# Moving the self-loop product of a graph layer from the preparation into the main pass, with each tile's messages begun earlier

## The edit

The stage that computed `base` is taken out of `prepare`, with its transposes, products, copies, additions and store. Its edge work is done for two turns at a time, the table's parts get two buffers, x three, and the subtraction on `w_sb` is VectorE's. The bias goes into the self-loop weight itself: the table's row has a column of ones, and the weight matrix is made to suit it. In the main pass each tile loads its rows of x and of the table, TensorE turns the three parts with six bfloat16 matmuls, ScalarE copies, TensorE multiplies by `slT`, and VectorE adds x. A tile's steps begin one period after its own and not two; its messages stand at steps 10, 12, 16 and 19, after 17(t+1)+9 chunks are added, where it was 17(t+2)-3, and the flag's check of the lists follows that bound. The remaining steps are moved, the output bias `bo` is loaded ahead of the 42 kept tiles.

```diff
-BACK = 2
+BACK = 1
 TAIL = 4
+SLACK = 9
...
-    base = nc.dram_tensor("base", (NP, D), F32, kind="Internal").ap()
...
-            for n, ahead in enumerate((3, 0)):
+            for n, ahead in enumerate((CPT - SLACK, 0)):
...
-            def add_x(i, k):
-
-                pool.wait_ge(own_copied, i * TPT + k + 1)
-                pool.wait_ge(xb_ok, i * TPT + k + 1)
-                nc.gpsimd.tensor_tensor(own[:, i % 2, k, :], own[:, i % 2, k, :], xb[:, k, :], ALU.add).then_inc(own_ok, 1)
-
-            for i in range(TURNS):
-                for k in range(TPT):
-                    if i:
-                        add_x(i - 1, k)
-
-                        pool.wait_ge(own_ok, (i - 1) * TPT + k + 1)
-                    if k == 0:
-                        pool.wait_ge(x_in[i % XR], (i // XR + 1) * 16)
-                    nc.gpsimd.tensor_tensor(xb[:, k, :], x_t[:, i % XR, k, :], slb[:, :], ALU.add).then_inc(xb_ok, 1)
-                if i == TURNS // 2:
-
-                    pool.wait_ge(rel_in, 16 * (DH + 1))
-                    pool.wait_ge(ones_col, 2)
-                    for h in range(DH):
-                        nc.gpsimd.tensor_tensor(w_sb[:, h, :, 0:D], w_sb[:, h, :, 0:D], w_last[:, :, :], ALU.subtract).then_inc(rel_ok, 1)
-                if i == 0:
-                    nc.gpsimd.memset(acc[:, :, :], 0.0).then_inc(acc_ok, 1)
-            for k in range(TPT):
-                add_x(TURNS - 1, k)
+            nc.gpsimd.memset(acc[:, :, :], 0.0).then_inc(acc_ok, 1)
...
+            def own_weights():
+
+                for h in range(DH):
+                    dve.wait_ge(sl_ps, h + 1)
+                    nc.vector.tensor_copy(slT[:, h, :], p_sl[:, h, 0:D]).then_inc(sl_ok, 1)
+                dve.wait_ge(sl_ps, DH + 1)
+                dve.wait_ge(sl_ok, DH)
+                nc.vector.tensor_tensor(slT[:, :, :], slT[:, :, :], p_sl[:, 0:1, 0:D].to_broadcast((P, DH, D)), ALU.subtract).then_inc(sl_ok, 1)
...
                 dve.wait_ge(x_in[i % XR], (i // XR + 1) * 16)
                 for k in range(TPT):
-                    nc.vector.bn_stats(stats[:, k, :], x_t[:, i % XR, k, :]).then_inc(stats_ok, 1)
+                    e = nc.vector.bn_stats(stats[:, k, :], x_t[:, i % XR, k, :])
+                e.then_inc(stats_ok, 1)
+                if i == 1:
+                    own_weights()
+                if i < EDGE_TURNS:
+                    edge_turn(i)
+                dve.wait_ge(stats_ok, i + 1)
                 for k in range(TPT):
...
+                if i == EDGE_TURNS:
+                    judge()
+                    temperature()
+                if FOLD_AT <= i < FOLD_AT + DH:
+                    h = i - FOLD_AT
+                    if h == 0:
+                        dve.wait_ge(rel_in, 16 * (DH + 1))
+                        dve.wait_ge(ones_col, 2)
+                    nc.vector.tensor_tensor(w_sb[:, h, :, 0:D], w_sb[:, h, :, 0:D], w_last[:, :, :], ALU.subtract).then_inc(rel_ok, 1)
...
-            def own_product(i, k):
-                n = i * TPT + k
-                pe.wait_ge(hT_ok, n + 1)
-                if n >= 2:
-
-                    pe.wait_ge(own_copied, n - 1)
-                for h in range(DH):
-                    last = nc.tensor.matmul(p_own[:, n % 2, 0:D], hT[:, n % 2, h, :], slT[:, h, :], start=(h == 0), stop=(h == DH - 1))
-                last.then_inc(own_ps, 1)
...
-    S_DEG, S_XS, S_STATS, S_AGGR, S_VAR, S_STD, S_RSTD, S_XN = 14, 15, 16, 17, 18, 19, 21, 22
-    S_XT, S_XTC, S_LG, S_ADD, S_MIN, S_EXP = 23, 24, 26, 28, 29, 30
-    S_INV, S_REAL, S_SW, S_SUM, S_TOK, S_SWT, S_SWTC, S_OUT = 35, 36, 37, 39, 43, 47, 48, 50
-    STEPS = 3 * CPT
-    MSG = (1, 4, 7, 11)
+    S_HT, S_HTC, S_OWN, S_OWNADD = 3, 4, 6, 7
+    MSG = (10, 12, 16, 19)
+    S_DEG, S_XS, S_STATS, S_AGGR, S_VAR, S_STD, S_RSTD, S_XN = 22, 23, 24, 25, 26, 27, 29, 30
+    S_XT, S_XTC, S_LG, S_ADD, S_MIN, S_EXP = 31, 32, 34, 36, 37, 38
+    S_INV, S_REAL, S_SW, S_SUM, S_TOK, S_SWT, S_SWTC, S_OUT = 43, 44, 45, 47, 48, 55, 56, 57
+    S_CLEAR = 25
+    STEPS = 4 * CPT
...
-    def load_base(sp, i, k):
+    def load_own(sp, i, k):
         t = i * TPT + k
         behind(sp, xs_ok, t - TPT + 1)
-        sp.dma_start(bs[:, k, :], base[bass.ds(t * P, P), :]).then_inc(bs_in[k], 16)
+        sp.dma_start(bs[:, k, :], x[bass.ds(t * P, P), :]).then_inc(bs_in[k], 16)
+        sp.dma_start(hrow[:, k, :], table[bass.ds(t * P, P), :]).then_inc(bs_in[k], 16)
...
+        if n == S_OWNADD:
+            dve.wait_ge(own_ps, t + 1)
+            nc.vector.tensor_tensor(bs[:, k, :], p_x[:, 0:D], bs[:, k, :], ALU.add).then_inc(own_ok, 1)
...
+        if n == S_HT:
+            pe.wait_ge(bs_in[k], i * 32 + 32)
+
+            behind(pe, xT_ok, t if general else t - 1)
+            behind(pe, own_ok, t)
+            for h in range(DH):
+                for a in range(PARTS):
+                    e = nc.tensor.matmul(p_x[:, h * P:(h + 1) * P], hrow[:, k, a * D + h * P:a * D + (h + 1) * P], ident_bf[:, :],
+                                         start=(a == 0), stop=(a == PARTS - 1))
+            e.then_inc(hT_ps, 1)
+        if n == S_OWN:
+            pe.wait_ge(hT_ok, t + 1)
+            for h in range(DH):
+                e = nc.tensor.matmul(p_x[:, 0:D], hT[:, h, :], slT[:, h, :], start=(h == 0), stop=(h == DH - 1))
+            e.then_inc(own_ps, 1)
         if n == S_XT:
             behind(pe, xT_ok, t)
+            pe.wait_ge(own_ok, (t + 1 if general else min(t + 2, TILES)) if isinstance(t, int) else t + 1 if general else t + 2)
...
-                        done = CPT * (t + BACK) - 3
+                        done = CPT * (t + BACK) + SLACK
...
-                            if off == 0 and c in MSG:
-                                messages(turn_, at_, MSG.index(c))
-                            tile_pe(pe, turn_ * TPT + at_, at_, off + c)
+                            if off + c in MSG:
+                                messages(turn_, at_, MSG.index(off + c))
+                            tile_pe(pe, turn_, at_, off + c)
```

More of the change, by code:

```diff
@@ L146, in prepare @@
     rest = sb(scope, "p_rest", [P, TPT, D - 1])
[L147 to L150, removed]
+    parts = sb(scope, "p_parts", [P, 2, TPT, TW], BF16)
     stats = sb(scope, "p_stats", [P, TPT, 6])
@@ L156, in prepare @@
     slw = sb(scope, "p_slw", [P, DH, D])
[L157 to L160, removed]
+    pick = sb(scope, "p_pick", [P, P])
+    raw = sb(scope, "p_raw", [MC, 4, 2, P], I32)
+    rows = sb(scope, "p_rows", [MC, 2, 4, 2, P])
     key = sb(scope, "p_key", [MC, 2, 2, P])
-    junk = sb(scope, "p_junk", [MC, P])
+    place = sb(scope, "p_place", [MC, 2, P])
+    junk = sb(scope, "p_junk", [MC, 2, P])
     ends = sb(scope, "p_ends", [MC, 3, TURNS])
@@ L198, in prepare @@
     hn_ok = sem("hn_ok")
[L199 to L205, removed]
+    table_out = [sem(f"table_out{b}") for b in range(2)]
     hi_ok = sem("hi_ok")
@@ L209, in prepare @@
     lo_ok = sem("lo_ok")
-    base_out = [sem(f"base_out{b}") for b in range(2)]
-    raw_in = [sem(f"raw_in{b}") for b in range(2)]
+    raw_in = sem("raw_in")
     rows_ok = sem("rows_ok")
+    order_ok = sem("order_ok")
     ends_ok = sem("ends_ok")
@@ L260, in store_table @@
             def store_table(i):
                 sp.wait_ge(lo_ok, i + 1)
[L262 to L266, removed]
+                sp.dma_start(nodes(table, i), parts[:, i % 2, :, :]).then_inc(table_out[i % 2], 16)
             load_x(0)
             load_edges(0)
-            load_edges(1)
+            load_x(1)
@@ L311, in _ @@
             nc.gpsimd.memset(ident[:, :], 0.0)
+            nc.gpsimd.memset(pick[:, :], 0.0)
             nc.gpsimd.memset(most[:, :], 0.0)
-            nc.gpsimd.memset(parts[:, :, D - 1:TW:D], 0.0)
+            nc.gpsimd.memset(parts[:, :, :, D - 1:TW:D], 0.0)
             nc.gpsimd.memset(w_sb[:, :, :, D:MW], 0.0)
@@ L377, in edge_turn @@
                     dve.wait_ge(cols_ps, e - 1)
[L378 to L383, removed]
+                start = rows[:, b, 0, :, 0:1]
+                nc.vector.tensor_tensor(place[:, :, :], rows[:, b, 0, :, :], start.to_broadcast((MC, 2, P)), ALU.subtract).then_inc(loc_ok, 1)
+                nc.vector.tensor_tensor(junk[:, :, :], rows[:, b, 0, :, :], rows[:, b, 3, :, :], ALU.subtract).then_inc(order_ok, 1)
+                nc.vector.tensor_copy(ends[:, 1, 2 * e:2 * e + 2], rows[:, b, 0, :, 0])
+                nc.vector.tensor_copy(ends[:, 2, 2 * e:2 * e + 2], rows[:, b, 0, :, P - 1]).then_inc(ends_ok, 1)
                 dve.wait_ge(loc_ok, e + 1)
-                nc.vector.scalar_tensor_tensor(out=key[:, b, 0, :], in0=rows[:, b, 1, :], scalar=float(LOC), in1=key[:, b, 1, :],
+                nc.vector.scalar_tensor_tensor(out=key[:, b, :, :], in0=rows[:, b, 1, :, :], scalar=float(LOC), in1=place[:, :, :],
                                                op0=ALU.mult, op1=ALU.add).then_inc(key_ok, 1)
+                dve.wait_ge(order_ok, e + 1)
```

(124 more changed lines are left out.)

167 lines of the change are left out of this document (76 added, 91 removed).

## The program it belongs to

```python
def _L0_gnn_ref(h, weight, sl_w, sl_b, edge_index, edge_type, num_nodes):
    src, dst = (edge_index[0], edge_index[1])
    hW = jnp.einsum('nd,rde->rne', h, weight)
    msg = hW[edge_type, src]
    m = jax.ops.segment_sum(msg, dst, num_segments=num_nodes)
    deg = jax.ops.segment_sum(jnp.ones_like(dst, dtype=h.dtype), dst, num_segments=num_nodes)
    deg = jnp.maximum(deg, 1.0)[:, None]
    return h @ sl_w.T + sl_b + m / deg
...
x = x + _L0_gnn_ref(_layernorm(x, axis=-1), ...)
x = x + _L0_ffn_ref(_layernorm(x, axis=-1)[None], ...)[0]
```

## Baseline

| what | value |
| --- | --- |
| time, median of 3 | 2721.43 us |
| the profiled execution: its time, its span | 2727.91 us, 2726.2 us |
| busy share of the span: PE, DVE, ACT, POOL | 81%, 58%, 35%, 69% |
| prepare: the last operation on the table's parts starts, and takes | 298.80 us, 2.02 us |
| POOL in prepare: adding `sl_b` to x; adding that to the product | 83.6 us, 75.7 us |
| after the last gathers (2455 us on): message matmuls on PE | 64, 16.7 us |
| output pass: its matmuls on PE over the whole span | 171.3 us |

### Profiler output for the unedited kernel

The page is one execution under the profiler, slowest core; times in us unless marked ns, Lnnn a source line. Parts: engine busy times, 40 slices in busy tenths (PEclk is TensorE's granted clock), DMA queues, the critical chain, the costliest instruction groups (busy, mean ns, idle before and its releaser), DMA issues. The chain is left out here.

```text
span 2726.2 us, 57612 instructions
## 1 busy us (share of the span) xinstructions
PE 2219.8 (81%) x16516; PEld 1786.5 (66%) x16516; DVE 1581.9 (58%) x3924; ACT 944.0 (35%) x2536; POOL 1883.0 (69%) x1994
## 2 busy tenths in 40 slices
PE   3567478888888888988888888888888888886899
PEld 2445366677666666766666676766767766664688
DVE  6685346656666665666666565666666665653222
ACT  3543213333334333333334343333434333333000
POOL 6565577777777777777777777777777777770450
PEclk9876679999999999999999999999999999997799
DMA  3743456666666666666666666666666666662992
GB/s 116 271 166 152 141 155 176 176 178 177 177 178 178 178 185 176 178 176 180 176 177 181 177 186 177 178 177 181 180 179 188 180 181 174 177 174 84 350 298 76
DMA packets 184107, 488.32 MB, mean 179 GB/s; under 512 B 36965, under 2 KB 72813, under 8 KB 181967
## 3 DMA queue, kind: packets, MB, share of 16 engines
q0 software_dynamic: 106624, 327.66, 42.8%
q1 hardware_dynamic: 63023, 143.64, 14.6%
q10 hardware_dynamic: 14112, 12.85, 1.4%
HBM read 400.51 MB, written 83.50 MB: 178 GB/s over the span
## 5 line engine op out<-in xcount | busy, mean ns | idle before, releaser
L1151 POOL DMA_INDIRECT a_rows<-table,a_idx x1666 | 1632.9, 980 | 509.0 <-issue 356.7
L1235 DVE TENSOR_TENSOR acc<-acc,ap_chunk 128x256 f32 x1666 | 694.5, 417 | 692.1 <-PE ap_chunk L1296 629.3
L1296 PE MATMUL ap_chunk<-a_spot,a_rows 128*128 128x128 bf16 x9996 | 767.6, 224 | 342.3 <-DMA a_rows<-table,a_idx 173.3
L1296 PEld LDWEIGHTS ap_chunk<-a_spot,a_rows 128*128 128x128 bf16 x9996 | 634.1, 100 | 503.0 <-DVE acc L1235 192.2
L1311 PE MATMUL ap_acc<-w_sb,acc 128*128 128x257 f32 x3136 | 822.5, 407 | 0.7 <-DVE s_sx L776 0.7
L1311 PEld LDWEIGHTS ap_acc<-w_sb,acc 128*128 128x128 f32 x3136 | 601.6, 202 | 80.7 <-issue 0.9
L841 ACT ACTIVATE s_ex<-s_lg,s_least 128x64 f32<-128x64 f32 x784 | 261.3, 334 | 721.7 <-DVE s_least L804 721.7
L1215 DVE TENSOR_TENSOR a_spot<-a_count,keys 128x512 bf16<-128x512 bf16 (+1 forms) x392 | 281.1, 718 | 1.0 <-issue 1.0
L834 ACT ACTIVATE s_xT<-sp_x 128x256 f32<-128x256 f32 x98 | 37.6, 383 | 528.1 <-PE sp_x L868 521.8
L1176 ACT ACTIVATE acc<-acc 128x2048 f32<-128x2048 f32 x98 | 185.9, 1897 | 66.4 <-DVE s_deg L768 66.4
L884 PEld LDWEIGHTS sp_tok<-s_xn,s_sw 128*128 128x128 f32 x784 | 150.8, 193 | 65.6 <-issue 47.0
(11 more groups left out here) (152 smaller groups left out, 1585.6 us busy)
## 6 DMA issues: line engine op xcount, KB each, us to landing
mid<-s_sx SPq DMA_DIRECT2D x98, 384.0 KB
o_sl<-mid SPq DMA_DIRECT2D x98, 384.0 KB, 5.3
a_rows<-table,a_idx POOLq DMA_INDIRECT x1666
table<-p_parts SPq DMA_DIRECT2D x14, 1344.0 KB, 6.0
p_x<-in_x SPq DMA_DIRECT2D x14, 896.0 KB
base<-p_own SPq DMA_DIRECT2D x14, 896.0 KB, 7.8
s_bs<-base SPq DMA_DIRECT2D x98, 128.0 KB
out<-o_ot ACTq DMA_DIRECT2D x98, 128.0 KB, 3.8
```

Of the source, the lines that this page charges most:

```text
L1151: pool.indirect_dma_start(out=rows[:, c, :], out_offset=None, in_=table, in_offset=bass.IndirectOffsetOnAxis(ap=idx[:, k, c:c + 1], axis=0 ...
L1235: nc.vector.tensor_tensor(a, a, p_chunk[:, c % BANKS, 0:D].rearrange("p (a l) -> p a l", l=LOC), ALU.add).then_inc(added, 1)
L1296: e = nc.tensor.matmul(p_chunk[:, c % BANKS, h * P:(h + 1) * P], rows[:, c, n * D + h * P:n * D + (h + 1) * P], spot[:, c, :], start=(n == ...
```

## Expected

Taken as bounds: one turn's chain of work in the preparation, gathers on GpSimd in the main pass. Sum: 2721 - 85 (preparation) - 9 - 2 (tail) + 15 (main pass) = 2640 us, range 2600 to 2688.

## On the chip

Run time went down by 4.6%.

The changed kernel takes 2596.48 us (median of 4 runs, 2592.4 to 2600.86) where the kernel before takes 2721.28 us: ratio 0.9543, 95% interval 0.9526 to 0.956, faster by 124.8 us. The forecast of 2640 us had the direction, and its range, 2600 to 2688 us, begins 3.5 us above the measured time.

The account below looks back on a forecast made before the run.

Parts of the forecast that it names:

- the new limit: Preparation: without the self-loop product a turn is bound by VectorE, 137 us over 14 turns, 9.8 us each.
- the gain at 85 us: Preparation: the table is complete at about 220 us where it was about 305, minus 85 us.
- 14 turns at 11 us plus about 65 us: Preparation: turns 154 us; edge lists, checks, weight subtraction, start and last store about 65 us.
- The turn's sum: Preparation, VectorE: a turn's operations sum to 9.8 us, estimated as 11 us with small steps and waits.
- The same four groups: Preparation, VectorE: statistics, normed rows, remainder and lowest part, summing to 137 us over 14 turns.
- 15 us for bursts and a colder clock: Main pass: the product mostly fits into slack behind the gathers; charged 10 us for bursts, 5 us for colder PE clock.
- the strongest way to slower: Main pass: PE takes over the pace, period 21.9 to 23.1 us, 118 us cost, about 2743 us; slower had chance 0.04.
- 11 us off behind the last gather: Tail: last tile's messages begin a period earlier, about 9 us for its 32 products; earlier bias load 2 us.

## Looking back

### Why the direction was right and the range just missed

**The main cause: the preparation is 121.2 us shorter, and it took two things.** The first gather starts at 190.0 us where it started at 311.2, and the whole span is 127.1 us shorter. Taking the self-loop transposes, products, copies, additions and store out of the preparation, alone, started the gathers at 255.1 us. Then ScalarE waited 76.9 us for the table's store, 7.9 before, because the turn's three parts had one buffer; with a second buffer as well they started at 211.5 us and the kernel took 2620.8 us. Taking the second buffer back out of the changed kernel cost 53.6 us (2650.1 against 2596.5), with VectorE idle 53.9 us before the remainders in place of 0.1. The last 21.5 us of the earlier start are the rest of the new preparation (edge lists in pairs, a third buffer of x, the weight subtraction on VectorE) and were not taken apart. Nor was the second buffer tried with the self-loop work still in place: that work's own buffers `xb`, `own` and `hT` take 23,552 bytes per partition (7,168 + 14,336 + 2,048), and the second buffer of parts takes 10,752.

**The forecast saw the new limit and undersized the gain.** It said that without the product VectorE would bound a turn of the preparation, and in the changed kernel it does: from one turn's statistics to the next there is no gap. It did not see that taking the product out is not enough for that: with the one buffer left, VectorE was still idle 58.9 us before the remainders. It put the gain at 85 us, and it was 121. The mis-sized term is the time of the preparation that remains. The forecast had the table complete at 220 us, 14 turns at 11 us plus about 65 us, where it had been 305. VectorE ended its last operation on the table's parts at 179.5 us and at 300.8 before; with the same 4 us behind it as in the forecast's 305, the 220 us are 184: 14 turns at 9.5 us, and 51 us for the rest. That gives 21 us from the turns and some 14 from the rest, and with them the missing 36 or so.

The turn's sum was taken from durations of the kernel before, 9.8 us, with 1.2 us put on top for small steps and waits. The same four groups sum to 8.8 us after the change (122.7 us over 14 turns), which leaves 0.8 of the 9.5 for the small steps. The durations of the kernel before were lengthened by GpSimd. The normed rows fell from 45.4 to 32.9 us: 7.7 us of that stood in two rows beside GpSimd's subtractions on the edge layer's weights, which the change gives to VectorE, and 4.8 us in 15 rows beside its additions. The remainders fell from 30.3 to 28.3. With the self-loop work, additions and all, left out of the kernel before, the normed rows took 32.9 us there too, and GpSimd's subtractions, still there, met none of them. With as many additions put back on GpSimd in the changed kernel, on data that nobody reads, the normed rows took 61.3 us and the kernel 2634.8 us. Why the rest of the preparation is 14 us shorter than forecast was not taken apart.

**Right in the outcome, wrong in the charge: the main pass pays nothing.** The forecast charged 15 us for bursts and a colder clock. The gathers took 2132.8 us from first to last where they took 2139.1. The product cost 33.2 us of TensorE in a window of 448 us, and GpSimd issued 350 gathers in it where it had issued 348, with the same 0.3 us between two of them. With the product left out of the changed kernel the gathers took 2139.2 us and the kernel 2603.0 us. So the strongest way to slower, TensorE taking over the pace, did not come: its share went from 85% to 88% (528.65 of 600 us) and not to the 92% forecast, in part because the messages became shorter. A tile's message matmuls took 404 ns each before, 387 after, and 423 with the product left out.

**Wrong: the end gained nothing.** The forecast took 11 us off behind the last gather, 9 since the last messages begin a period earlier and 2 for the earlier load of the output bias; the part from the last gather to the end went from 275.9 to 276.3 us. About 2 us came: the output pass, from its first matmul to the end, took 174.0 us and not 176.0. The 9 did not: that pass began 102.3 us behind the last gather where it began 99.9 us behind it. The earlier beginning is worth more than was forecast: put back to two periods, it cost 17.7 us there (294.0). The moved steps and the product spend it, the product 3.2 us, since with it left out the end took 273.1. Without chunks between, a period took 12.85 us in the old order, 1.35 of them TensorE's waits, and 18.50 in the new one with the product, 4.07 of them TensorE waiting for the normed rows of one tile with the next tile's messages behind it. The step that failed was to price TensorE's products by their sum, where the order of waits counts.

**Not settled.** The 6 us in the stretch of gathers lie in the durations of the gathers themselves: 1632.9 us busy before the change and 1626.6 after it, with 509.0 and 511.1 us between them. The three kernels that have both the product in the main pass and the earlier beginning took 2128.7, 2132.8 and 2132.8 us from first to last gather; the five that lack one of them, the kernel before among them, took 2138.7 to 2142.2. That is one profiled execution of each, and why the gathers run shorter stays open.

### What to carry to other kernels

When work leaves a stage that several engines share, ask first what its waits had covered: here the wait for a store from a single buffer came out from under it, 76.9 us, and the gain of taking the work out went from 56.1 to 99.7 us only with a second buffer. Durations of VectorE taken while GpSimd computes beside it are too long for a forecast in which GpSimd falls silent, and a mean does not show whether all are a little longer or, as here, two of 98 are ten times as long. And steps interleaved for a full stream should be read again for the end of the stream, where nothing fills the waits between them.

### What was not expected of the hardware

**More work on TensorE raised its granted clock.** With the self-loop product in the main pass the granted clock of the window 1000 to 1600 us was 1.00, the level of 2.4 GHz throughout; with it left out, and nothing else, 0.94, a mean of the two levels, 1.2 and 2.4 GHz. The message matmuls, 653 and 656 records in 448 us, took 160.7 and 181.1 us: 20.4 us came back of the 33.2 that the product costs there. Over four executions of each, the granted clock of the whole kernel was 0.975 to 0.98 with the product and 0.936 to 0.94 without. Two kernels that also lack the product in the main pass, with the old order of steps, stood at 0.97 and 0.95 in that window. The Trainium skill, "TensorE: Matmul & The Clock Gate", Part 1, says that the clock is set by how busy the engine has recently been. These runs agree in direction.

**VectorE and GpSimd hold each other up, and the order decides who pays.** With float32 additions put back on GpSimd in the changed kernel, the normed rows (one tensor with scalars per partition) went from 407 to 693 ns, and some operations on 119x14 numbers from 0.17 to 0.58 us or more. The statistics (409 and 405 ns) and the remainders (2018 and 2022 ns) did not move. But beside the remainders and the lowest parts it was GpSimd that paid. Of its 196 additions, 611 ns at the median, 29 took 2.2 to 2.6 us, and 27 of these ran beside such an operation of VectorE:

```profile
40.52 2.01 DVE L421 TENSOR_TENSOR p_parts<-p_rest,p_parts 128x1785 bf16<-128x1785 f32 x1
40.52 2.47 POOL L338 TENSOR_TENSOR p_slw<-p_slw 128x256 f32<-128x256 f32 x1
```

In the kernel before, some remainders began while an addition was running. Then the remainder took 2.49 us where it takes 2.02 alone, and the next addition, begun under it, took 2.38 where it takes 0.72:

```profile
214.28 0.72 POOL L342 TENSOR_TENSOR p_own<-p_own,p_xb 128x256 f32<-128x256 f32 x1
214.40 2.49 DVE L435 TENSOR_TENSOR p_rest<-p_hn,p_parts 128x1785 f32<-128x1785 f32 x1 [7.34 <-ACT p_parts L515]
215.09 2.38 POOL L352 TENSOR_TENSOR p_xb<-p_x,p_slb 128x256 f32<-128x256 f32 x1
```

The Trainium skill, "SBUF — State Buffer", "Who interferes with whom", says that VectorE's two-port modes, which such scalar operations can enter, and operations with two SBUF inputs share a port pair with GpSimd; the one that issues first holds the pair for its whole instruction and the other waits. The trace agrees, for the normed rows, for the remainders and for the additions beside them. Whether the normed rows ran in a two-port mode no trace here shows.
